# First layer's expert activations made transposed, with their gates spread over partitions through DRAM

**Profile.** How to read it: one execution, slowest core, us unless ns; L and a number is a source line. 1 busy time by engine, 2 the same in 40 slices (tenths; PEclk the granted TensorE clock), 3 DMA queues, 4 the chain that set the end, 5 groups by cost and what they waited for, 6 DMA issues and landing times.

```text
span 1123.0 us, 30006 instructions
## 1 busy us (share of the span) xinstructions
PE 1091.1 (97%) x10822; PEld 996.0 (89%) x10822; DVE 822.3 (73%) x2448; ACT 722.4 (64%) x2194; POOL 291.1 (26%) x396
## 2 busy tenths in 40 slices
PE   7999999999999999999999999999999999999886
PEld 6998989899898989989898998989899898998765
DVE  3557668787777877778787777878778787877674
ACT  3757485775848577584856748486684857747433
POOL 3102231322313133141313313231331313212231
PEclk8999999999999999999999999999999999999998
DMA  4000000000000000000000000000000000000000
GB/s 155 9 4 9 1 12 4 12 1 13 0 2 10 0 12 0 9 3 2 10 0 12 0 5 8 2 10 0 12 0 2 10 5 5 0 9 1 4 2 5
DMA packets 14154, 10.14 MB, mean 9 GB/s; under 512 B 3616, under 2 KB 13856, under 8 KB 13984
## 3 DMA queue, kind: packets, MB, share of 16 engines
q1 hardware_dynamic: 14112, 9.57, 2.8%
HBM read 8.52 MB, written 1.05 MB: 9 GB/s over the span
## 4 chain that ended last, share of the span: by engine, by line
PE 87%; DVE 8%; ACT 2%; issue 2%; POOL 1%; DMA 0%; DVEq 0%; POOLq 0%
PE core_bank L595 24%; PE core_bank L597 24%; PE layer_bank L607 7%; PE pre_bank L671 5%; PE layer_bank L739 3%; PE layer_bank L847 3%; PE pre_bank L647 3%; PE layer_bank L860 3%; PE layer_bank L751 2%; PE layer_bank L757 2%; PE layer_bank L829 2%; DVE F L1050 2%; PE pre_bank L816 1%; PE layer_bank L732 1%; DVE negmax L1081 1%
## 5 line engine op out<-in xcount | busy, mean ns | idle before, releaser
L597 PEld LDWEIGHTS core_bank<-F,EE 128*128 128x128 f32 x2560 | 314.1, 192 | 53.2 <-issue 30.5
L597 PE MATMUL core_bank<-F,EE 128*128 128x128 f32 x2560 | 340.5, 277 | 3.9 <-DVE F L1050 3.9
L595 PE MATMUL core_bank<-E_work 128*128 128x128 f32 x2048 | 269.6, 277 | 0.5 <-DVE F L1050 0.5
L595 PEld LDWEIGHTS core_bank<-E_work 128*128 128x128 f32 x2048 | 247.0, 192 | 4.8 <-issue 4.1
L922 ACT ACTIVATE EE<-core_bank 128x512 f32<-128x512 f32 x320 | 184.7, 604 | 60.7 <-PE core_bank L595 59.5
L1050 DVE SCALAR_TENSOR_TENSOR F<-E_work,core_bank 128x512 f32<-128x512 f32 x256 | 170.4, 676 | 66.4 <-ACT EE L922 64.3
L926 ACT ACTIVATE E_work<-core_bank 128x512 f32<-128x512 f32 x256 | 152.5, 606 | 50.8 <-PE core_bank L597 49.1
L1371 POOL TENSOR_TENSOR A<-A,rinv 128x512 f32<-128x512 f32 x64 | 66.7, 1042 | 230.3 <-DVE rinv L1086 230.1
L926 ACT ACTIVATE E_last<-core_bank 128x512 f32<-128x512 f32 x64 | 38.2, 597 | 114.8 <-PE core_bank L597 113.0
L932 ACT ACTIVATE P<-S,negmax 128x128 f32<-128x128 f32 x240 | 93.2, 397 | 1.5 <-DVE negmax L1292 1.5
L1349 POOL TENSOR_TENSOR rstd_q<-mv_q,const_eps 128x1 f32<-128x1 f32 x15 | 2.9, 192 | 309.9 <-DVE mv_q L1058 309.9
(11 more groups left out here) (263 smaller groups left out, 2062.8 us busy)
## 6 DMA issues: line engine op xcount, KB each, us to landing
packed<-weights_dram SPq DMA_DIRECT2D x1, 3577.0 KB, 13.7
x_pre<-x_dram SPq DMA_DIRECT2D x16, 64.0 KB, 1.7
ctxT_pre<-ctxT_dram SPq DMA_DIRECT2D x16, 64.0 KB, 1.7
x_post<-x_dram SPq DMA_DIRECT2D x16, 64.0 KB, 1.9
ctxT_post<-ctxT_dram SPq DMA_DIRECT2D x15, 64.0 KB, 1.8
out_dram<-x SPq DMA_DIRECT2D x15, 64.0 KB, 1.5
packed<-weights_dram SPq DMA_DIRECT2D x1, 387.0 KB, 3.2
mask_post<-mask_dram SPq DMA_DIRECT2D x15, 16.0 KB, 1.7
```

The source lines that it names most:

```text
L595: last = mm(out, src[:, hd, :], src[:, hd, :], start=True, stop=True)
L597: last = mm(out, EE[:, hd, :], F[:, hd, :], start=True, stop=True)
```

**Old kernel.**

- median of three runs: 1124.64 us
- the profiled execution's own time: 1124.78 us
- its span: 1123.0 us
- busy share of PE, PEld, DVE, ACT, POOL: 97%, 89%, 73%, 64%, 26%
- the chain that ended last, by engine: PE 87%, DVE 8%, ACT 2%, issue 2%, POOL 1%
- 570 to 635 us: PE, DVE, ACT, POOL busy of 65 us: 64.75, 50.30, 43.48, 16.80 us; granted clock 1.00
- 1060 to 1090 us: PE busy of 30 us: 25.46 us
- 1090 to 1123 us: PE busy of 33 us: 20.84 us; granted clock 0.88

**Task.**

```python
weights, idx = _gate(x, w_gate)            # 16 experts in 4 groups, the best 4 of the 2 best groups
combine = (one_hot(idx, 16) * weights[..., None]).sum(1)                  # tokens x 16
g = silu(einsum('th,efh->tef', x, w1_e))   # 16 experts of width 64
u = einsum('th,efh->tef', x, w3_e)
routed = einsum('tef,ehf,te->th', g * u, w2_e, combine)
shared = silu(x @ w1_s.T) * (x @ w3_s.T) @ w2_s.T                         # width 128
x = x + routed + shared
```

**Modification.** The first layer's up projections take the weights as the stationary side and the activations as the moving side, so that `hiddenT` is written by VectorE directly; four matmuls of 128 columns stand where one of 512 stood. The nine transposes and the three ScalarE copies are gone. The gates now have to lie along the free axis and differ by partition half: VectorE transposes them in 32 by 32 blocks, SyncE stores them by four DMAs into a DRAM scratch and reads them back by two broadcasting DMAs into `combine_spread`, and GpSimd waits for those before it multiplies. The tables of places are changed throughout; on GpSimd the first multiplication by the gates now stands ahead of the second layer's `root3`, where it stood behind it.

```diff
@@ SyncE
+            def spread_combine(p):
+                sp.wait_ge(combineT_ready, p + 1)
+                for q in range(GROUPS):
+                    rows = slice(32 * q, 32 * q + E0N)
+                    sp.dma_start(combine_d[:, 32 * q:32 * q + 32], combineT[rows, :]).then_inc(combine_stored, 16)
+                sp.wait_ge(combine_stored, 16 * GROUPS * (p + 1))
+                pairs_d = combine_d.rearrange("(k e) t -> e k t", e=2)
+                for e in range(2):
+                    half = slice(64 * e, 64 * e + 64)
+                    sp.dma_start(combine_spread[half, :, :], pairs_d[e].unsqueeze(0).broadcast_to([64, E0N // 2, P])).then_inc(combine_loaded, 16)
...
                 load_mask(c - 1)
+                spread_combine(c - 1)
@@ TensorE
-            def transpose_hidden(p, i, last):
...
-                for k in range(4 * i, min(4 * i + 4, CHUNKS)):
-                    end = turn(finish_bank(i, last)[:, P * (k - 4 * i):P * (k - 4 * i + 1)], hidden[:, P * k:P * (k + 1)], ident)
-                end.then_inc(hiddenT_ready, 1)
-
             def project_down(p):
-                pe.wait_ge(hiddenT_copied, 3 * p + 3)
+                pe.wait_ge(hidden0_scaled, 2 * p + 2)
+                pe.wait_ge(hidden0_ready, 3 * p + 3)
...
                 a = AT["w1"][0] + BANK * i
-                mm(bank[0][:, :], xnT[0][:], W[:, a:a + BANK], start=True, stop=True).then_inc(gate_up_ready, 1)
+                for k in range(GROUP):
+                    made = mm(bank[0][:, P * k:P * (k + 1)], W[:, a + P * k:a + P * (k + 1)], xnT[0][:], start=True, stop=True)
+                made.then_inc(gate_up_ready, 1)
...
@@ ScalarE
-            def copy_hiddenT(p, i, last):
...
@@ VectorE
                 weigh_chosen(p, 0, 0, lambda k: step(5 + k), E0N, 4)
+                dve.wait_ge(combine_ready[0], p + 1)
+                v.transpose(out=combineT[:], in_=combine[0][:]).then_inc(combineT_ready, 1)
...
-                v.scalar_tensor_tensor(out=hidden[:, BANK * i:BANK * i + n], in0=act_g[:, 0:n], scalar=0.5, in1=lin,
-                                       op0=ALU.mult, op1=ALU.mult).then_inc(hidden0_ready, 1)
+                v.scalar_tensor_tensor(out=hiddenT[0][:, 4 * i:4 * i + n // P, :], in0=by(act_g[:, 0:n], P), scalar=0.5,
+                                       in1=by(lin, P), op0=ALU.mult, op1=ALU.mult).then_inc(hidden0_ready, 1)
@@ GpSimd
-                    pool.wait_ge(combine_ready[0], p + 1)
+                    pool.wait_ge(combine_loaded, 32 * (p + 1))
                     pool.wait_ge(hidden0_ready, 3 * p + i + 1)
...
+                    part = hiddenT[0][:, 4 * i:4 * i + 4, :]
+                    g_.tensor_tensor(part, part, combine_spread[:, 4 * i:4 * i + 4, :], ALU.mult).then_inc(hidden0_scaled, 1)
@@ places of the loop's body (of the same kind in the other tables)
 PE_AT
-            "finish.up_linear": (45, 57,), "finish.up_shared": (63,), "finish.hidden_T": (70, 73, 74,),
-            "finish.down": (78,), 
+            "finish.up_linear": (40, 55,), "finish.up_shared": (63,), "finish.down": (76,),
 DVE_AT
-            "finish.gate_groups": (41,), "finish.gate_experts": (42,), ... "second.x3": (50,), "second.norm3": (57,),
+            "finish.gate_groups": (39,), "finish.gate_experts": (46,), ... "second.x3": (54,), "second.norm3": (57,),
 POOL_AT
-            "finish.combine": (77, 79,), "second.root3": (77,)
+            "finish.combine": (77, 78,), "second.root3": (78,)
```

More of the change, by code:

```diff
@@ L50, with build @@
 FIRST = AT["ones"][1]
-def build(nc, x_d, ctxT_d, mask_d, w_d, out_d):
+def build(nc, x_d, ctxT_d, mask_d, w_d, out_d, combine_d):
     B = x_d.shape[0]
@@ L122, in build @@
         greater, equal, rank = both("greater", E0N * E0N), both("equal", E0N * E0N), both("rank", E0N)
-        choice, chosen, total, combine = both("choice", E0N), both("chosen", E0N), both("total", 3), both("combine", E0N)
+        choice, chosen, total, combine = both("choice", E0N), both("chosen", E0N), both("total", 3), both("combine", 2 * E0N)
         act_t, act_g = sb("act_t", BANK), sb("act_g", BANK)
-        hidden = sb("hidden", CHUNKS * P)
+        combineT, combine_spread = sb("combineT", 2 * E0N), sb("combine_spread", E0N // 2, P)
         hiddenT = both("hiddenT", CHUNKS, P)
@@ L160, in build @@
         tanh_done, swish_ready, hidden0_ready = sem("tanh_done"), sem("swish_ready"), sem("hidden0_ready")
-        hiddenT_ready, hiddenT_copied, down0_ready = sem("hiddenT_ready"), sem("hiddenT_copied"), sem("down0_ready")
+        down0_ready = sem("down0_ready")
         hidden0_scaled = sem("hidden0_scaled")
+        combineT_ready, combine_stored, combine_loaded = sem("combineT_ready"), sem("combine_stored"), sem("combine_loaded")
         ctx_post_loaded, mask_loaded, end_loaded = sem("ctx_post_loaded"), sem("mask_loaded"), sem("end_loaded")
@@ L338, in build @@
-            "finish.down": (78,), "second.x_T": (4,), "second.qkv": (5,), "second.scores": (8,),
-            "second.P_T": (36, 39, 42, 45,), "second.P_v": (48,), "second.out": (49,), "second.xn_T": (61,),
-            "second.logits": (68,), "second.up": (69, 70, 71,), "second.down": (74, 77, 78,),
+            "core.Av_turned": (6,), "before.x_T": (13,), "before.qkv": (15,), "before.scores": (23,),
+            "before.A_T": (43, 47, 48, 54,), "before.colsum_T": (63,), "before.scale": (66,),
@@ new lines, in build @@
+            "before.gram": (66, 70, 73, 76, 77, 79,), "finish.u_E": (2, 5, 8, 16,), "finish.u_turned": (3, 6, 11,),
+            "finish.out": (21,), "finish.xn_T": (26,), "finish.logits": (29,), "finish.up_gate": (36, 50,),
+            "finish.up_linear": (40, 55,), "finish.up_shared": (63,), "finish.down": (76,), "second.x_T": (3,),
+            "second.qkv": (5,), "second.scores": (8,), "second.P_T": (39, 40, 41, 42,), "second.P_v": (50,),
+            "second.out": (54,), "second.xn_T": (62,), "second.logits": (64,), "second.up": (64, 67, 68,),
@@ L341, in build @@
+            "second.down": (71, 72, 75,),
         }
         ACT_AT = {
[L343 to L347, removed]
@@ L348, in build @@
-            "second.relu": (68, 69, 70,),
+            "core.AvT": (5,), "core.Av_kept": (51,), "before.x_T": (10,), "before.q_k": (15,),
+            "before.exp": (28, 34, 39, 41,), "before.A_T": (41, 48, 54, 55,), "finish.u_E": (1, 4, 8,),
+            "finish.xn_T": (26,), "finish.gate_exp": (29,), "finish.tanh": (35, 51, 70,), "second.x_T": (3,),
+            "second.k": (3,), "second.exp": (10, 15, 17, 23,), "second.P_T": (39, 40, 41, 42,), "second.P_v": (51,),
+            "second.xn_T": (61,), "second.gate_exp": (62,), "second.relu": (63, 65, 66,),
@@ L349, in build @@
         }
         DVE_AT = {
[L351 to L360, removed]
+            "before.norm_stats": (6,), "before.norm": (10,), "before.v": (15,), "before.max": (24, 29, 30, 33,),
@@ new lines, in build @@
+            "before.inverse_sum": (34, 35, 41, 47,), "before.colsum": (49, 56, 57, 63,), "before.colmax": (63,),
+            "before.scale": (64,), "before.E_first": (67, 72, 73, 75, 76, 78,), "finish.u_turned": (0, 4, 15,),
+            "finish.X": (16,), "finish.x1": (18,), "finish.norm": (22,), "finish.logits": (28,),
+            "finish.swish": (36, 52, 70,), "finish.linear": (43, 58,), "finish.linear_shared": (70,),
+            "finish.gate_groups": (39,), "finish.gate_experts": (46,), "finish.x2": (76,), "second.norm_stats": (0,),
@@ L361, in build @@
+            "second.norm": (0,), "second.q_v": (2,), "second.copy": (10, 11, 14, 16,),
+            "second.max": (13, 14, 16, 17,), "second.inverse_sum": (32, 33, 34, 35,), "second.x3": (54,),
+            "second.norm3": (57,), "second.logits": (64,), "second.gate": (64,), "second.hidden": (64, 65, 66,),
+            "second.weigh": (70, 71,), "second.sum": (71,), "second.x4": (73,),
         }
         POOL_AT = {
-            "second.root_bo": (35,), "second.mask_k": (39,), "before.mask_k": (39,),
@@ L364, in build @@
-            "second.normalise": (43, 64, 67, 68,), "before.normalise": (65, 68, 69, 71,), "finish.x_bo": (24,),
-            "finish.root": (63,), "finish.combine": (77, 79,), "second.root3": (77,), "second.fill": (35,),
-            "before.root": (39,),
+            "second.root_bo": (16,), "second.mask_k": (28,), "before.mask_k": (31,),
+            "second.normalise": (37, 59, 60, 61,), "before.normalise": (64, 67, 68, 71,), "finish.x_bo": (10,),
+            "finish.root": (34,), "finish.combine": (77, 78,), "second.root3": (78,), "second.fill": (22,),
@@ L367, in build @@
+            "before.root": (31,),
         }
@@ L398, in build @@
             "second0": {
-                "second.x_T": (2,), "second.qkv": (5,), "second.scores": (9,), "second.P_T": (37, 44, 49, 52,),
-                "second.P_v": (55,), "second.out": (56,), "second.xn_T": (62,), "second.logits": (63,),
-                "second.up": (63, 67, 69,), "second.down": (97, 100, 114,),
```

(139 more changed lines are left out.)

**Outcome.** The edit cost 2.4% of the run time.

The changed kernel takes 1151.88 us (median of four runs, 1148.88 to 1154.9) against 1124.64 us: a ratio of 1.0243, with a 95% interval of 1.0224 to 1.0262. It is slower, and outside the range that was given. The profiled execution took 1154.9 us.

A forecast was written before the change was run, and what follows sets the result against it. The prediction took TensorE to bound the kernel in the loop: 1124.6 us less 20 for its saved work, plus 2 in the tail and 3 of loop stalls, gave 1109.6, say 1109 us; range 1101 to 1121 us.

The forecast's parts named there:

- the third term: In the loop: VectorE held at the second layer's norm root and PE behind it, 0.2 us per element, 3 us in all.
- The stalls in the loop: In the loop: VectorE waits at the second layer's `norm3` for GpSimd's root, PE behind it; 0.2 us per element, 3 us.
- half step 57: In the loop's 80 half steps per element, 0.78 us each: reloaded gates land near 57, where VectorE wants `norm3`.
- strongest rival: In the loop: reload takes 8 us or more, VectorE stands 2 us per element, time 1126 us; slower overall had 0.09.
- The two DMA hops take 5 to 6 us: Gates' store to DRAM and reload, in loop and tail: 5 to 6 us, from a 1.5 us store and 3.2 us load.
- PE is bound in the loop: In the loop: work leaving PE shortens time one for one, about 1.35 us per element, 20 us over 15 of 16 elements.
- a transpose at 0.165 us: On PE in the loop: transposes take 0.165 us each, so removing them saves 1.48 us per element.
- 0.1 had been counted: On PE: cutting 512 column projections in four costs 0.1 us per element, taken as the upper side.
- The tail loses 2 us: After the loop: nothing hides the hops, so the down projection starts at 1085.5 to 1086.5 instead of 1084.17; about 2 us lost.

**Why the prediction was wrong.**

The forecast was 1109 us, from 20 us less work on TensorE, 2 us lost in the tail and 3 us of stalls in the loop. The step that failed is the third term. **In the loop, GpSimd's first multiplication by the gates stood in its queue ahead of the root of the second layer's norm, and waited there for two DMA hops in a row, the store of the gates into DRAM and their reload; VectorE waited for the root, and TensorE for VectorE. With that one place moved back the kernel took 1109.45 us instead of 1151.88, 42.4 us less, and 1.3% less than before the change.** The Trainium skill, PSUM — Partial Sum Buffer, section Engine vs sequencer instructions, says that GpSimd's queue is strictly first in, first out; the trace agrees: the root's input was ready at 584.00 us and the root began at 587.3, behind the multiplication.

Point by point:

- **The stalls in the loop, 0.2 us per element for VectorE held at that root and PE behind it, 3 us in all.** This is the step that failed. The place was right, the size was not. The stall cost 3.5 us per element (68.5 against 64.98 with the order mended), 42 us over twelve elements: 1.8 us in which PE shows as idle, about 1.3 us from the clock (eight stretches of 3.4 us or more, 30.7 us together, at half rate, so half of that time is lost), and 0.4 us that is left over. The allowance left out the clock entirely: it was 1.00 in the loop before, and went to 0.5 behind PE's pause. Without the pause it stayed at 1.00 through the loop. The queue's order was in hand, and with it that a late gate would be passed on in full: a landing near half step 57 and a root wanted at 57 is no slack, and an error of 2 us in the estimate of the hops goes straight to PE. (The half steps were counted from an element of 62 us, where the loop's is 66.31; that moves the landing by less than one.) The forecast did name this path as its strongest rival, a reload of 8 us or more, VectorE held for 2 us per element, 1126 us, within the 0.09 that it gave to slower. The hops took 8.0 us and VectorE was held for 2.98 us in the element in the middle of the trace; even so the rival's time was 26 us too low.
- **The two DMA hops take 5 to 6 us.** They take 8.0. I added the landing times of one store and one load (1.5 and 3.2 us). Four stores are issued one after the other at about 0.43 us each, 1.3 us before the last one's landing of 1.41 begins to count; then come 0.59 us to issue the first reload and 4.21 for the second. The Trainium skill, DMA: Bandwidth & Descriptors, section Anatomy of one DMA — SWDGE (gpsimd) path, gives about 2.0 us of fixed time per DMA on GpSimd's path; these DMAs go by SyncE, and its stores of 2 KB landed in 1.4 us.
- **PE is bound in the loop, and what leaves it shortens the time, 1.35 us per element.** The mechanism is right. That the size came out, 66.31 to 64.98 us or 1.33 us less with the order mended, is luck, for its parts were not those of the sum. I priced a transpose at 0.165 us, busy time over count. In the loop before, from one start on PE to the next, it is less (start us, us, instruction):

```profile
517.03 0.60 PE L732 MATMUL layer_bank<-packed,hidden 128*128 128x128 f32 x4
517.47 0.86 PE L671 MATMUL pre_bank<-A_T 128*128 128x136 f32 x6
```

Four transposes take 0.44 us, 0.11 each, so nine are worth 0.98 us and not 1.48. The four projections cost 0.23 us more, 3.67 against 3.44 us; the cut alone cost 0.14 us, where 0.1 had been counted. The gap was closed by two things that the sum did not have: 0.25 us of idle time on PE per element that is gone, and the core's own 320 matmul instructions, which take 36.80 us per element from start to start where they took 37.30. Which of the retuned places gives that was not tried. Small shifts elsewhere take back about 0.17 us.

- **The tail loses 2 us.** Its sum was off by 0.4 us to begin with: gates at 1078.0, hops of 5 to 6 us and two multiplications of 1.04 us give 1085.1 to 1086.1 us, not 1085.5 to 1086.5. By the profiled executions, what follows the gates of the next to last element took 95.3 us before, 99.7 after and 97.9 with only the order mended, so 2.6 us are lost there, near the forecast. But that is the sum of two larger parts. The last element's gates come 2.9 us sooner behind those of the element before it (47.2 us instead of 50.1), and what follows them takes 5.5 us longer (50.7 instead of 45.2). With the order mended the down projection starts 10.9 us behind the gates, where it was 6.2 before: the hops take 8.3 us, and the two multiplications 2.49 instead of 2.08. After 4.57 us of idle PE the projection then runs at the lower clock and takes 4.21 us instead of 2.02, which the forecast had left out as well. Taking the wait for the reload away altogether gave 1104.13 us, 5.3 us less than with only the order mended.

The mended kernel's 1109.45 us stands next to the 1109 that were forecast, but the forecast held 3 us of stalls that this kernel doesn't have.

Other explanations were tried. The order alone, put into the kernel before, took 1123.29 us, which is no difference from 1123.89 beside it: it costs only together with the late gates. The traffic of the reloads, 512 KB per element, ran unchanged in the variants of 1109.45 and 1104.13 us, so it isn't the cause of the loss. Nor is the side that is stationary, or any of the other places that moved: they are the same in the variant of 1109.45 us.

**What to carry to other kernels.**

A wait for a DMA in an in-order queue is paid by whatever stands behind it, even from another stage, as GpSimd's root was here: put it behind the work that a busier engine waits for, and check the order again when a local value becomes one that comes through DRAM. Price such a detour from the producer to the consumer, with each issue in series and each landing, and ask what the slack is against an error of two or three microseconds in it. Where TensorE is the limit, a pause of it can cost more than its length, for the clock may be lower behind it: here 1.8 us of pause per element cost 3.5 us.

**What the runs showed of the hardware.**

- In each of 13 elements of the loop PE stood idle for 1.2 to 1.6 us (2.2 in one) and, 0.8 us after the end of that, for another 0.4 us. In 8 of them the granted clock fell to 0.5 within about 1 us of that second stretch; in the other 5 it stayed at 1.00. The length of the first stretch didn't decide it: one of 1.20 us was followed by the fall, one of 1.42 us was not.
- A GpSimd multiplication of 128x512 float32 took 1.27 us with a dense second operand, and 1.04 us where the second operand was broadcast along the free axis, in the kernel before. It was 1.27 us too with a dense tile of constants that no DMA wrote, so it isn't the DMA.
- The busy time of a group over its count isn't always what one instruction adds: it was 0.165 us for the transposes, which follow one another at 0.11 us.
